# Two-byte ids, paced table loads, pair sums stored pair-major, and one-hots by a two-tensor compare in a DLRM tower kernel

**Trace summary.** How to read it: one execution, slowest core, us unless ns; L and a number is a source line. 1 busy time by engine, 2 the same in 40 slices (tenths; PEclk the granted TensorE clock), 3 DMA queues, 4 the chain that set the end, 5 groups by cost and what they waited for, 6 DMA issues and landing times.

```text
span 157.8 us, 3646 instructions
## 1 busy us (share of the span) xinstructions
PE 115.6 (73%) x1572; PEld 99.3 (63%) x1572; DVE 60.4 (38%) x167; ACT 67.4 (43%) x118; POOL 74.2 (47%) x76
## 2 busy tenths in 40 slices
PE   5899299906976974569998269489632998669594
PEld 5777178606946973549988158289411996569392
DVE  0696699129955725013620000079000008002700
ACT  4784997059925944008316003710700145402231
POOL 4778788877874756720257700728774000000000
PEclk9999959975895697555999965957965599969999
DMA  3899952899220211110011200101111000000000
GB/s 86 301 352 368 403 191 64 234 414 358 70 62 25 59 53 32 55 33 4 4 50 45 57 19 4 33 21 33 50 50 50 4 4 0 4 4 4 0 0 1
DMA packets 6385, 14.21 MB, mean 90 GB/s; under 512 B 2465, under 2 KB 2977, under 8 KB 6370
## 3 DMA queue, kind: packets, MB, share of 16 engines
q1 hardware_dynamic: 4194, 9.53, 16.8%
q0 software_dynamic: 2176, 4.46, 9.6%
HBM read 13.99 MB, written 0.00 MB: 89 GB/s over the span
## 4 chain that ended last, share of the span: by engine, by line
PE 62%; issue 22%; DMA 7%; SPq 3%; DVE 2%; ACT 2%; DVEq 0%
PE picked L604 15%; PE picked L608 14%; PE gram L635 13%; PE mlp L658 9%; DMA raw<-in_tbl 5%; PE mlp L668 5%; PE rowsT L619 5%; DVE square L563 1%; DMA ids_sb<-in_ids 1%; PE mlp L677 1%; SPq L368 1%; PE mlp L648 1%; SPq L355 1%; ACT embT L425 1%; SPq L346 1%
## 5 line engine op out<-in xcount | busy, mean ns | idle before, releaser
L400 POOL DMA_INDIRECT rows_sb<-in_tbl,ids_sb x68 | 73.3, 1078 | 45.5 <-PE rowsT L619 23.7
L604 PE MATMUL picked<-onehot,hi 128*128 128x256 f32 (+1 forms) x100 | 36.4, 379 | 10.7 <-issue 10.0
L533 DVE TENSOR_SCALAR onehot<-ids_all,number 128x256 fp32r<-128x256 int32 (+1 forms) x100 | 33.2, 402 | 21.3 <-PE picked L608 9.2
L608 PE MATMUL picked<-onehot,lo 128*128 128x256 f32 (+1 forms) x100 | 34.7, 363 | 2.6 <-issue 2.5
L635 PE MATMUL gram<-embT 128*32 128x27 f32 x1024 | 21.1, 212 | 18.6 <-issue 18.6
L604 PEld LDWEIGHTS picked<-onehot,hi 128*128 128x128 f32 x100 | 23.7, 237 | 14.9 <-issue 13.3
L635 PEld LDWEIGHTS gram<-embT 128*32 128x32 f32 x1024 | 16.2, 127 | 24.5 <-issue 23.8
L608 PEld LDWEIGHTS picked<-onehot,lo 128*128 128x128 f32 x100 | 23.8, 238 | 3.7 <-issue 1.9
L658 PE MATMUL mlp<-featsT,w_sb 128*128 128x128 f32 x96 | 14.9, 316 | 3.1 <-issue 1.7
L452 ACT ACTIVATE onehot_act<-ids_all,minus 128x256 fp32r<-128x256 int32 (+1 forms) x32 | 15.4, 552 | 3.0 <-DMA ids_all<-in_ids_rows 3.0
L515 DVE TENSOR_TENSOR lo<-raw,hi 128x1024 fp32r<-128x1024 f32 (+2 forms) x11 | 12.7, 1178 | 9.4 <-ACT hi L414 8.9
(11 more groups left out here) (29 smaller groups left out, 87.1 us busy)
## 6 DMA issues: line engine op xcount, KB each, us to landing
raw<-in_tbl SPq DMA_DIRECT2D x8, 512.0 KB
ids_all<-in_ids_rows SPq DMA_DIRECT2D x2, 768.0 KB, 7.9
raw<-in_tbl SPq DMA_DIRECT2D x2, 640.0 KB
rows_sb<-in_tbl,ids_sb POOLq DMA_INDIRECT x68
w_sb<-in_w SPq DMA_DIRECT2D x1, 768.0 KB
ids_all<-in_ids_rows SPq DMA_DIRECT2D x2, 256.0 KB, 3.5
ids_all<-in_ids_rows SPq DMA_DIRECT2D x1, 512.0 KB
w_sb<-in_w SPq DMA_DIRECT2D x1, 512.0 KB
```

Of the source, the lines that this page charges most:

```text
L400: pool.indirect_dma_start(rows_sb[:, n % ROWS_RING, x, :], None, tables[f], bass.IndirectOffsetOnAxis(ap=ids_sb[:, t, f:f + 1], axis=0),). ...
L533: made = dve.tensor_scalar(columns[:, y, :], ids_all[:, at * PART:at * PART + count], number[:, size, c + y:c + y + 1], None, ALU.is_equal)
L604: pe.matmul(picked[:, u % 2, at:at + count], hi[:, table_columns(k, c, c + 1)], ones[:, x * count:(x + 1) * count], start=(c == 0), stop=F ...
L608: final = pe.matmul(picked[:, u % 2, at:at + count], lo[:, table_columns(k, c, c + 1)], ones[:, x * count:(x + 1) * count], start=False, s ...
```

**Timings so far.**

| what | value |
|---|---|
| time, median of 3 runs | 159.12 us (157.33 to 159.56) |
| the profiled execution: its time, its span | 159.76 us, 157.8 us |
| TensorE matmul busy | 115.6 us (73%) |
| VectorE, ScalarE busy | 60.4 us (38%), 67.4 us (43%) |
| GpSimd busy | 74.2 us (47%) |
| chain that ended last | PE 62%, issue 22%, DMA 7%, queue of SyncE 3%, VectorE 2%, ScalarE 2% |
| bytes moved by DMA | 14.21 MB |

**Reference program.**

```python
e = jnp.stack([tbl_0[ids[:, 0]], ..., tbl_26[ids[:, 26]]], axis=1)      # 512 x 27 x 128
dot = jnp.einsum('bnd,bmd->bnm', e, e)                                   # 512 x 27 x 27
z = dot.reshape(512, 729)[:, [i * 27 + j for j in range(1, 27) for i in range(j)]]
h = jnp.concatenate([z, dense_ctx], axis=1)                              # 512 x 367
h = jnp.maximum(h @ W_top1 + b_top1, 0.0)                                # 512
h = jnp.maximum(h @ W_top2 + b_top2, 0.0)                                # 256
y = h @ W_top3                                                           # 512 x 1
```

**Modification.**

- The ids of the ten small tables, which every partition gets a copy of, are stored in two bytes instead of four, and come in four pieces by table instead of five pieces by table and half; no piece waits for picking to be done any more.
- The load of table k is issued only when table k-2 has landed; the small weights and the dense values are issued after all tables.
- VectorE makes two one-hot pieces (1024 columns) with one `tensor_tensor` compare of broadcast ids and broadcast row numbers, instead of two or four `tensor_scalar` compares of 512 or 256 columns.
- The pair sums are written by TensorE and kept in `sums` with the pair index outside and the sample group inside, so that VectorE's block transpose reads and writes contiguous columns.
- The ring of gathered rows has eight groups instead of six, and six matmuls on the identity stand before and after the last tile's transposes of features.

```diff
--- before.py
+++ after.py
@@ -7,6 +7,7 @@
 FP32 = mybir.dt.float32
 FP32R = mybir.dt.float32r
 INT32 = mybir.dt.int32
+INT16 = mybir.dt.int16
 ALU = mybir.AluOpType
 ACT = mybir.ActivationFunctionType
 
@@ -115,22 +116,11 @@
 ONEHOT_RING = 8
 ACT_RING = 2
 RAW_RING = 4
-ROWS_RING = 6
+ROWS_RING = 8
 WARM_UP = 14
 
-
-
-IDS_BLOCKS = 2 * FULL + (NS - FULL)
-IDS_PIECES = [(0, 2, 0, None), (2, 4, 2, None), (4, 2 * FULL, 4, None), (2 * FULL, IDS_BLOCKS, 2 * FULL, None),
-              (0, NS - FULL, IDS_BLOCKS, (NS - FULL) // 2 - 1)]
-
-
-def ids_at(k, first):
-
-    if k < FULL:
-        return min(k, 2), 2 * k
-    return (3, FULL + k) if first == 0 else (4, k - FULL)
-
+IDS_PIECES = [(0, 1), (1, 2), (2, FULL), (FULL, NS)]
+IDS_PIECE = [n for n, (a, b) in enumerate(IDS_PIECES) for _ in range(a, b)]
 
 
 UNIT_LOOKUPS = [1, 0, 1, 1, 1, 1, 2]
@@ -233,7 +223,10 @@
     gram(3, 3)
     steps(3, ("pack",))
     steps(2, ("layer2", 0), ("layer2", 1), ("layer3",))
-    steps(3, ("features",), ("layer1", 0), ("layer1", 1), ("layer2", 0), ("layer2", 1), ("layer3",))
+    order.append(("warm", 4))
+    steps(3, ("features",))
+    order.append(("warm", 2))
+    steps(3, ("layer1", 0), ("layer1", 1), ("layer2", 0), ("layer2", 1), ("layer3",))
     return order
 
 
@@ -260,7 +253,7 @@
         w3_sb = sb("w3_sb", [P, K3])
         b1_sb = sb("b1_sb", [P, K2])
         b2_sb = sb("b2_sb", [P, K3])
-        ids_all = sb("ids_all", [P, IDS_BLOCKS * PART], INT32)
+        ids_all = sb("ids_all", [P, NS, BATCH], INT16)
         raw = sb("raw", [P, RAW_RING, MAX_CHUNKS * DIM])
         hi = sb("hi", [P, SLOT_AT[-1]], FP32R)
         lo = sb("lo", [P, SLOT_AT[-1]], FP32R)
@@ -271,7 +264,7 @@
         minus = sb("minus", [P, len(SIZES), MAX_CHUNKS])
         w1_sb = sb("w1_sb", [P, K1, H1])
         w2_sb = sb("w2_sb", [P, K2, H2])
-        sums = sb("sums", [P, GROUPS, NF])
+        sums = sb("sums", [P, NF, GROUPS])
         square = sb("square", [P, ROOM])
         featsT = sb("featsT", [P, K1 * P])
         h1T = sb("h1T", [P, K2 * P])
@@ -323,6 +316,10 @@
 
             return embT[:, t, 0:P * NF].rearrange("p (s f) -> p s f", f=NF)
 
+        def gram_entries(half):
+
+            return gram[:, half, 0:NF * HALF].rearrange("p (j g) -> p j g", g=HALF)
+
         SETUP = len(SIZES) + 2
 
         def step_chunks(k, step):
@@ -340,17 +337,17 @@
         @block.sync
         def _(sp):
             def load_ids(n):
-                first, last, row, done = IDS_PIECES[n]
-                if done is not None:
-                    sp.wait_ge(piece_used, FIRST_PIECE[done + 1])
-                sp.dma_start(ids_all[:, first * PART:last * PART].rearrange("p (b s) -> p b s", s=PART),
-                             ids_rows[row:row + last - first, :].unsqueeze(0).broadcast_to([P, last - first, PART])
+                first, last = IDS_PIECES[n]
+                sp.dma_start(ids_all[:, first:last, :],
+                             ids_rows[first:last, :].unsqueeze(0).broadcast_to([P, last - first, BATCH])
                              ).then_inc(ids_all_in[n], 16)
 
             def load_table(k):
+
                 n = CHUNKS[k]
+                if k >= 2:
+                    sp.wait_ge(table_in[(k - 2) % RAW_RING], 16 * ((k - 2) // RAW_RING + 1))
                 if k >= RAW_RING:
-                    sp.wait_ge(hi_done, STEPS_BY[k - RAW_RING + 1])
                     sp.wait_ge(lo_done, STEPS_BY[k - RAW_RING + 1])
                 sp.dma_start(raw[:, k % RAW_RING, 0:n * DIM],
                              tables[SELECTED[k]].rearrange("(p c) d -> p (c d)", c=n)
@@ -364,16 +361,14 @@
             load_ids(1)
             load_table(2)
             load_ids(2)
+            load_table(3)
+            load_table(4)
+            load_ids(3)
+            for k in range(5, NS):
+                load_table(k)
             for dst, src in ((w3_sb, w3), (b1_sb, b1), (b2_sb, b2)):
                 sp.dma_start(dst[:, :], src).then_inc(small_in, 16)
             sp.dma_start(feats[:, :, NPAIRS:FEATURES], dense.rearrange("(t p) e -> p t e", p=P)).then_inc(dense_in, 16)
-            load_table(3)
-            load_ids(3)
-            for k in range(4, 7):
-                load_table(k)
-            load_ids(4)
-            for k in range(7, NS):
-                load_table(k)
             sp.dma_start(w1_sb[:, :, :], w1.rearrange("(k p) n -> p k n", p=P)).then_inc(w1_in, 16)
             sp.dma_start(w2_sb[:, :, :], w2.rearrange("(k p) n -> p k n", p=P)).then_inc(w2_in, 16)
             sp.wait_ge(y_done, TILES)
@@ -440,17 +435,16 @@
 
                 tables, first, count = UNITS[u]
                 r = u % ACT_RING
-                act.wait_ge(ids_all_in[ids_at(tables[-1], first)[0]], 16)
+                act.wait_ge(ids_all_in[IDS_PIECE[tables[-1]]], 16)
                 if u >= ACT_RING:
                     act.wait_ge(piece_used, FIRST_PIECE[u - ACT_RING + 1])
                 for p in range(ACT_PIECES):
                     k, c = UNIT_PIECES[u][p - ACT_PIECES]
                     size = SIZES.index(CHUNKS[k])
-                    _, at = ids_at(k, first)
                     for x in range(BATCH // count):
                         column = p * BATCH + x * count
                         act.activation(onehot_act[:, r, column:column + count],
-                                       ids_all[:, at * PART:at * PART + count], ACT.Abs,
+                                       ids_all[:, k, first:first + count], ACT.Abs,
                                        bias=minus[:, size, c + x:c + x + 1]).then_inc(distance_done, 1)
                 act.wait_ge(distance_done, DISTANCES[u + 1])
                 act.activation(onehot_act[:, r, :], onehot_act[:, r, :], ACT.Relu,
@@ -478,9 +472,7 @@
                         act.wait_ge(gram_full, 2 * t + 1)
                         if t:
                             act.wait_ge(square_done, t)
-                        act.activation(sums[:, 0:HALF, :],
-                                       gram[:, 0, 0:HALF * NF].rearrange("p (g f) -> p g f", f=NF),
-                                       ACT.Copy).then_inc(sums_act, 1)
+                        act.activation(sums[:, :, 0:HALF], gram_entries(0), ACT.Copy).then_inc(sums_act, 1)
                 elif step[0] == "features":
                     t = step[1]
                     act.wait_ge(featsT_full, t + 1)
@@ -518,21 +510,19 @@
 
             def onehots(u):
                 tables, first, count = UNITS[u]
-                dve.wait_ge(ids_all_in[ids_at(tables[-1], first)[0]], 16)
+                dve.wait_ge(ids_all_in[IDS_PIECE[tables[-1]]], 16)
                 for p in range(0, len(UNIT_PIECES[u]) - ACT_PIECES, 2):
                     k, c = UNIT_PIECES[u][p]
                     size = SIZES.index(CHUNKS[k])
-                    _, at = ids_at(k, first)
                     n = FIRST_DVE[u] + p
                     x = 2 * BATCH // count
                     if n >= ONEHOT_RING:
                         dve.wait_ge(piece_used, DVE_PIECES[n + 1 - ONEHOT_RING] + 1)
                     r = n % ONEHOT_RING
-                    columns = onehot[:, r:r + 2, :].rearrange("p r (x s) -> p (r x) s", s=count)
-                    for y in range(x):
-                        made = dve.tensor_scalar(columns[:, y, :], ids_all[:, at * PART:at * PART + count],
-                                                 number[:, size, c + y:c + y + 1], None, ALU.is_equal)
-                    made.then_inc(onehot_done, 2)
+                    dve.tensor_tensor(onehot[:, r:r + 2, :].rearrange("p r (x s) -> p (r x) s", s=count),
+                                      ids_all[:, k, first:first + count].unsqueeze(1).broadcast_to([P, x, count]),
+                                      number_i[:, size, c:c + x].unsqueeze(2).broadcast_to([P, x, count]),
+                                      ALU.is_equal).then_inc(onehot_done, 2)
 
             dve.wait_ge(setup, len(SIZES))
             for n, chunks in enumerate(SIZES):
@@ -551,17 +541,15 @@
                         dve.wait_ge(gram_full, 2 * t + 2)
                         if t:
                             dve.wait_ge(square_done, t)
-                        dve.tensor_copy(sums[:, HALF:GROUPS, :],
-                                        gram[:, 1, 0:HALF * NF].rearrange("p (g f) -> p g f", f=NF)
-                                        ).then_inc(sums_dve, 1)
+                        dve.tensor_copy(sums[:, :, HALF:GROUPS], gram_entries(1)).then_inc(sums_dve, 1)
                 elif step[0] == "pack":
                     t = step[1]
                     dve.wait_ge(sums_act, t + 1)
                     dve.wait_ge(sums_dve, t + 1)
                     if t:
                         dve.wait_ge(packed, len(PACKING) * t)
-                    dve.transpose(square[:, 0:NF * QUAD].rearrange("p (j i) -> p j i", i=QUAD),
-                                  sums[:, :, :].rearrange("p g j -> p j g")).then_inc(square_done, 1)
```

(13 more changed lines are left out.)

**Forecast.** Up to the first pair sums the prediction took table loads to hold the kernel, the later stages being mostly TensorE's. Sum: 159.1 - 9.5 (early stages) - 0.9 (tail) = 148.7 us; predicted 148.5 us, range 142.5 to 155.0.

**Outcome.** Change in run time: +4.5%.

The changed kernel took 165.85 us (median; 164.31 to 166.84) where the kernel before took 158.75 us in the same comparison: a ratio of 1.0446 (95% interval 1.0396 to 1.0496), so slower by 4.5%. All ratios here compare only the executions within 1.5% of the fastest of their kernel, so they can differ from a ratio of medians. The profiled execution took 164.58 us, its span is 162.8 us, 5.0 us more than the 157.8 us before; the medians are 7.1 us apart.

What follows compares the result with a forecast made beforehand.

Steps and rivals of the forecast that it cites:

- the stalls for table loads (8.7 us): Before the first pair sums: TensorE's standstills of 2.9 + 5.8 = 8.7 us; most of this should go.
- the first stages be some 9.5 us shorter: Up to the pair sums: start near 48 to 51 us instead of 60.7; 9.5 us counted after waits between engines.
- a compare of 1024 columns: VectorE's new compare: 1.23 us assumed, as for the subtraction; 3.6 us added early, 4.5 saved later, even in total.
- the transpose: VectorE's block transpose in the tail: 1.91 us, about 1.0 once contiguous, so 0.9 us saved.
- The rival that the prediction feared: VectorE's compare at half the subtraction's pace: 23 early ones cost 28 us more, end near 168 us; slower given 0.05.
- The step that failed: Stages after the first pair sums: mostly TensorE's, so they move earlier as they are; no size of its own.
- the early gain: Stages before the pair sums: the 9.5 us counted there, taken in full off the 159.1 us.
- The tail: Kernel's end: one block transpose of 1.91 us on the path becomes about 1.0 us, saving 0.9 us.
- the added identity matmuls: In the tail: the extra matmuls on the identity fill waits; no time of their own was counted.

**Why the prediction was wrong.**

The prediction was 148.5 us; the kernel took 165.85 us, where the kernel before took 158.75. The main cause of the slower time is VectorE's compare with two sources in SBUF. Most of GpSimd's gathers beside it take 1.97 us instead of 0.94, so 22 instead of 30 of them have begun by 47 us, and more of them run beside the pair sums, where TensorE gets on only slowly until some us after they end: it starts one small matmul in 0.7 to 2.8 us, where it can do 64 in 0.94 us (the hold). With the old single-source compares put back alone the kernel took 158.81 us, with the same compare reading its numbers from PSUM 157.17, against 165.85 as changed. That no more was gained even then goes with the same hold: with 45 of the 68 gathers left out the changed kernel took 117.12 us, and with these 45 replaced by plain loads of the same size 116.37.

- That the stalls for table loads (8.7 us) would go, and the first stages be some 9.5 us shorter, was right. In the two stretches where TensorE had stood still (16.5 to 19.5 and 31.2 to 37.0 us) it is now busy for 1.53 and 4.90 us, and the pair sums start at 51.0 us instead of 60.7, at the end of the 48 to 51 us that were forecast.
- That VectorE would need 1.23 us for a compare of 1024 columns was right (1.215), and so was the transpose (about 1.0 us forecast, 1.079 measured). The rival that the prediction feared, a compare at half this pace and an end near 168 us, did not come; that the time lies near 168 us is a coincidence.
- **The step that failed** is the sentence that the later stages are mostly TensorE's and move earlier as they are. They are GpSimd's as much. From the first pair sums at 51.0 us to the end of their second quarter it took 38.5 us, against 10.3 before, while 27 gathers ran. The hold was there to be seen before: 18.6 us of TensorE's idle time in the pair sums of the old kernel ended in "issue" (waited for nothing that the profile shows), and the prediction did not ask which engine was active in it. In the changed kernel it is 34.3 us, and with the 45 gathers left out 2.2 us. The group of pair sums in the kernel before, the changed one and the one without these gathers:

```profile
L635 PE MATMUL gram<-embT 128*32 128x27 f32 x1024 | 21.1, 212 | 18.6 <-issue 18.6
...
L623 PE MATMUL gram<-embT 128*32 128x27 f32 x1024 | 21.5, 207 | 34.4 <-issue 34.3
...
L624 PE MATMUL gram<-embT 128*32 128x27 f32 x1024 | 13.3, 200 | 2.2 <-issue 2.2
```

- The same step misjudged what the early gain is worth. 68 gathers at 0.94 us and 0.30 us between two are 84 us of GpSimd's time at best, and TensorE loses much of the part of it that falls beside its later work. With the old single-source compares put back the picking was nearly through at 42.5 us, 15 us earlier than before, but the pair sums started only at 69.98 us (60.69 before), and the kernel gained 1.5% in all. With the ring of six put back as well it took 161.19 us, 0.9985 of the kernel before: the ids in two bytes, the paced loads and the contiguous transposes gained nothing there that can be told from noise (0.9924 to 1.0046).
- That compares of two tensors and gathers have anything to do with each other was no step at all. The kernel before only hints at it: three gathers beside its `lo` subtraction, also two sources in SBUF, took 1.96 to 2.16 us, but others there took 0.94 to 1.52, and one with no subtraction beside it took 2.07. The Trainium skill, page "SBUF — State Buffer", section "Who interferes with whom", says that a VectorE instruction with two SBUF inputs contends with a GpSimd instruction that reads SBUF; the 1.97 us agree, as does the mean of 1.006 us with one source in PSUM. The same section infers that the generation of descriptors is not slowed by such an instruction; here the gather as a whole was slowed, and no run tells which part of it.
- The tail gained 0.1 us, not 0.9. From the last pair sums to the last tile's transposes of features it took 3.74 us (150.15 to 153.89), before 3.85. VectorE's part did get shorter: its last copy before these transposes ends 3.14 us after the pair sums (at 153.29 us), before 3.80. But the added identity matmuls, which were counted as filling a wait, run 0.6 us past that copy and give most of it back:

```profile
152.90 1.16 PE L632 MATMUL rowsT<-identity 128*128 128x128 f32 x8
153.01 0.28 DVE L561 COPY y_sb<-mlp 1x128 f32<-1x128 f32 x1
...
153.89 0.49 PE L641 MATMUL mlp<-identity,feats 128*128 128x128 f32 x3
```

What it is in a gather that holds TensorE stays open. It is not the bytes, which plain loads moved at the same 50 GB/s (but from rows that lie in sequence). It is not the granted clock alone: with the gathers left out TensorE was busy without a break from 51 to 56 us at the lower level of its clock (0.50). It is not a wait that the profile shows. Nor is it shown what starts and ends the hold. With the old compares put back, TensorE's picking went on mostly at 0.12 us from one matmul to the next from 36.5 to 42.5 us beside gathers of 0.94 us without a break, and was held only after that. That hold lasted until 69.98 us, 5.5 us after a gather at 63.54 us, the last before a pause, had ended; in the changed kernel it lasted 4.8 us beyond (83.94 to 88.73 us). No run leaves the gathers out of the kernel before, so what they cost there is not known.

**What to carry to other kernels.**

When a change lets one engine's work start earlier, look up who else is active in the stretch where it will now run, and count that engine's backlog at that time: here 24 gathers were done instead of 37 when the pair sums started, and the stretch behind took 38.5 us instead of 10.3. Idle time put down to "issue" is no property of the stage that it falls in; line it up with the timelines of the engines that seem to have nothing to do with it. Before VectorE gets an instruction with two sources in SBUF beside GpSimd's gathers, compare the length of a gather beside such an instruction and elsewhere, and try the second source in PSUM.

**What the runs showed of the hardware.**

- A gather of 128 rows took GpSimd 0.94 us, and mostly 1.97 us beside VectorE instructions with two sources in SBUF (17 of 20 took 1.88 us or more); with one source in PSUM, at the same 1.21 us for the compare, the mean of all 68 gathers was 1.006 us instead of 1.228. The Trainium skill, page "SBUF — State Buffer", section "Who interferes with whom", has TensorE never wait on anyone; no run here tells whether the hold of TensorE has to do with SBUF at all.
- While GpSimd's gathers went on, and up to 5.5 us longer, TensorE started at the slowest one small matmul in 2.8 us, without a wait that the profile names; plain loads of as many rows on SyncE's queue did not hold it (27.88 us busy of 29.3). It is not so at all times: from 38 to 46 us in the changed kernel, beside gathers of 1.97 us, the picking ran mostly at 0.12 us from one matmul to the next, and so it did from 36.5 to 42.5 us beside gathers of 0.94 us with the old compares put back.
- VectorE's block transpose of 128x864 took 1.911 us with strided columns and 1.079 with contiguous ones.
